# Attention values made once per batch and projected through Wo, in place of a folded Wv and Wo

## The diff under test

The fold of Wv and Wo is gone. The values `v` are made once per batch, in two halves of 512 columns (eight heads each), from the split context and a split Wv. A mix now gives the transposed output of a head, 64 rows: the 64 columns of `v` are the weights and the transposed probabilities move; even and odd heads write the lower and the upper half of a bank's partitions. The mixes of two steps (2n-1 and 2n) form a burst. VectorE copies the burst's bank to SBUF, and a second product with the matching 128 rows of Wo (fp32, unsplit, two per step) adds up the batch in `mixed_ps`. q, k and v products share banks 5 and 6 in a new order; GpSimd splits the second halves of Wk and Wq and all of Wv in the prologue, and the memsets for the padded Wo are gone. The transposed probabilities have four buffers for two. The routing starts at step 22 for 19, and the opening of the output banks for the first half moves behind the third unit.

```diff
-    QSTEP, KSTEP = [1, 2, 3, 5], [1, 3, 4, 5]
+    QSTEP, KSTEP = [0, 2, 4, 5], [1, 3, 5, 5]
+    QBANK, KBANK = [5, 6, 5, 5], [6, 5, 6, 6]
+    BURSTS = ALL_STEPS // 2 + 1
...
-        b_h = sb("b_h", [P, HEADS, D], F32R)
-        b_l = sb("b_l", [P, HEADS, D], F32R)
-        u = sb("u", [P, 2, HEADS, D])
+        wv_hl = sb("wv_hl", [P, 2, INNER], F32R)
+
+        v = sb("v", [P, 2, INNER])
...
+        heads_t = sb("heads_t", [P, 2, 2, 2, T])
...
+        def burst(n):
+
+            return [t for t in (2 * n - 1, 2 * n) if 0 <= t < ALL_STEPS]
+
+        def burst_parts(n):
+
+            parts = [(t + 1) % 2 for t in burst(n)]
+            return slice(parts[0], parts[-1] + 1)
...
-            def fold_high_part(dst, ps, k, n):
-                act.wait_ge(fold_made, 2 * n + 2)
-                nc.scalar.activation(dst[:, 4 * k:4 * k + 4, :].rearrange("p h d -> p (h d)"), ps[:], ACT.Copy).then_inc(fold_high, 1)
...
-            def take_u(t, s):
-                act.wait_ge(u_made, t + 1)
-                heads = slice(GH * (s % GROUPS), GH * (s % GROUPS + 1))
-                nc.scalar.activation(u[:, s // GROUPS % 2, heads, :].rearrange("p h d -> p (h d)"), u_ps[:], ACT.Copy).then_inc(u_ready, 1)
+                nc.scalar.activation(q_sb[:, 2 * j:2 * j + 2, :].rearrange("p c t -> p (c t)"), ps[:], ACT.Copy).then_inc(q_ready, 1)
+
+            def take_v(n):
+                act.wait_ge(v_made, n + 1)
+                bb, half = n // 2 % 2, n % 2
+                nc.scalar.activation(v[:, bb, half * HALF:(half + 1) * HALF], bank[5 + half][:], ACT.Copy).then_inc(v_ready, 1)
...
-                    take_u(t + 3, s + 3)
+                    exp(t + 3, s + 3)
                 if t == ROUTER_STEP - 2:
                     take_ln2(0)
                 if t == ROUTER_STEP + 6:
                     take_ln2(1)
-                if p < PAIRS - 1 and s in QSTEP:
-                    j = QSTEP.index(s)
-                    take_q(j, (p + 1) * UNITS + j)
-                if t + 3 < ALL_STEPS:
-                    exp(t + 3, s + 3)
+                if s == 1:
+                    take_v(4 * p + 2)
+                if s == 3:
+                    take_v(4 * p + 3)
+                if p < PAIRS - 1:
+                    if s in QSTEP:
+                        j = QSTEP.index(s)
+                        take_q(j, (p + 1) * UNITS + j, bank[QBANK[j]])
+                    if s == 6:
+                        take_v(4 * p + 4)
+                    if s == 7:
+                        take_v(4 * p + 5)
...
+            def take_v(n):
+                dve.wait_ge(v_made, n + 1)
+                bb, half = n // 2 % 2, n % 2
+                nc.vector.tensor_copy(v[:, bb, half * HALF:(half + 1) * HALF], bank[5 + half][:]).then_inc(v_ready, 1)
+
+            def take_heads(n):
+                parts = burst_parts(n)
+                dve.wait_ge(heads_made, n + 1)
+                nc.vector.tensor_copy(heads_t[:, n % 2, parts].rearrange("p a c t -> p (a c t)"),
+                                      heads_ps[:, parts.start * 2 * T:parts.stop * 2 * T]).then_inc(heads_ready, 1)
...
+                if t % 2 == 0:
+                    take_heads(t // 2)
+                if p < PAIRS - 1:
+                    if s % 2 == 1 and s < 7:
+                        take_k(s // 2, (p + 1) * UNITS + s // 2, bank[KBANK[s // 2]])
                 if s == 5:
+                    finish_batch(2 * p, 0, t - 2)
+                if s == 1 and p > 0:
+                    finish_batch(2 * p - 1, 1, t - 2)
+                if s == 5 and p < PAIRS - 1:
+                    take_k(3, (p + 1) * UNITS + 3, bank[KBANK[3]])
+                if s == 7:
                     norm_batch(2 * p, 0)
-                if s == 7 and p < PAIRS - 1:
-                    norm_batch(2 * p + 1, 1)
+                if s == 3 and p > 0:
+                    norm_batch(2 * p - 1, 1)
...
-            def fold(w, w_pad, k, ps):
-                for i in range(2):
-                    nc.tensor.matmul(ps[:, i * 2 * D:(i + 1) * 2 * D], w[:, 2 * k + i, :],
-                                     w_pad[:, 2 * k + i].rearrange("p o d -> p (o d)"), start=True, stop=True).then_inc(fold_made, 1)
...
-            def make_u(t, s, b, first=False):
-                if not first:
-                    pe.wait_ge(u_ready, t)
-                heads = slice(GH * (s % GROUPS), GH * (s % GROUPS + 1))
-                split_product(u_ps[:], ctx_hl[:, 0, b, :], ctx_hl[:, 1, b, :], b_h[:, heads, :].rearrange("p h d -> p (h d)"),
-                              b_l[:, heads, :].rearrange("p h d -> p (h d)")).then_inc(u_made, 1)
+            def make_v(n):
+                b, half = n // 2, n % 2
+                at = slice(half * HALF, (half + 1) * HALF)
+                split_product(bank[5 + half][:], ctx_hl[:, 0, b, :], ctx_hl[:, 1, b, :], wv_hl[:, 0, at], wv_hl[:, 1, at]).then_inc(v_made, 1)
...
-            def mix(t, s, p):
-                bb, g = s // GROUPS, s % GROUPS
-                pe.wait_ge(probs_t_ready, t + 1)
-                pe.wait_ge(u_ready, t + 1)
-                if g == 0:
-                    pe.wait_ge(mixed_free, 2 * p + bb + 1)
-                for i in range(GH):
-                    last = nc.tensor.matmul(mixed_ps[:, 0:D], probs_t[:, s % 2, i, :], u[:, bb, GH * g + i, :],
-                                            start=(g == 0 and i == 0), stop=(g == GROUPS - 1 and i == GH - 1))
+            def mix(n):
+
+
+                ts = burst(n)
+                last_t = ts[-1]
+                pe.wait_ge(probs_t_ready, last_t + 1)
+                pe.wait_ge(v_ready, last_t // 2 + 1)
+                if n > 0:
+                    pe.wait_ge(heads_ready, n)
+                for t in ts:
+                    bb, g, part = t // GROUPS % 2, t % GROUPS, (t + 1) % 2
+                    for c in range(2):
+                        for o in range(2):
+                            i = 2 * c + o
+                            rows = slice(HEAD_DIM * o, HEAD_DIM * (o + 1))
+                            head = GH * g + i
+                            last = nc.tensor.matmul(heads_ps[rows, (2 * part + c) * T:(2 * part + c + 1) * T],
+                                                    v[:, bb, head * HEAD_DIM:(head + 1) * HEAD_DIM], probs_t[:, t % 4, i, :], start=True, stop=True)
+                last.then_inc(heads_made, 1)
+
+            def project(t):
+
+                n, part, g = (t + 1) // 2, (t + 1) % 2, t % GROUPS
+                pe.wait_ge(heads_ready, n + 1)
+                if t == 0:
+                    pe.wait_ge(wo_loaded, 16)
+                if g == 0 and t > 0:
+                    pe.wait_ge(mixed_free, t // GROUPS)
+                for c in range(2):
+                    last = nc.tensor.matmul(mixed_ps[:, 0:D], heads_t[:, n % 2, part, c, :], wo_sb[:, 2 * g + c, :],
+                                            start=(g == 0 and c == 0), stop=(g == GROUPS - 1 and c == 1))
                 last.then_inc(mixed, 1)
...
-            make_k(0, 0, 0, True)
+            make_k(0, 0, bank[6])
             pe.wait_ge(wqk_low[0], 2)
             pe.wait_ge(ln1_low, 1)
-            make_q(0, 0, 0, True)
-            make_k(1, 0, 1)
-            make_q(1, 0, 1)
-            pe.wait_ge(vo_loaded[0], 48)
-            fold(wv_sb, wo_pad, 0, bank[2])
+            make_q(0, 0, bank[5])
+            make_k(1, 0, bank[7])
+            make_q(1, 0, bank[3])
+            pe.wait_ge(wqk_low[1], 1)
+            pe.wait_ge(k_ready, 1)
+            make_k(2, 0, bank[6])
             scores(0, 0, 0, True)
-            fold(wv_sb, wo_pad, 1, bank[3])
-            scores(1, 1, 0)
-            pe.wait_ge(wqk_low[1], 1)
-            make_k(2, 0, 2)
+            scores(1, 1, 0, True)
+            turn_ln1(1)
             pe.wait_ge(wqk_low[1], 2)
-            make_q(2, 0, 2)
-            pe.wait_ge(fold_low, 1)
-            make_u(0, 0, 0, True)
-            pe.wait_ge(vo_loaded[1], 48)
-            fold(wv_sb, wo_pad, 2, bank[2])
-            make_k(3, 0, 3)
-            make_q(3, 0, 3)
-            turn_ln1(1)
-            pe.wait_ge(fold_low, 2)
-            make_u(1, 1, 0)
-            fold(wv_sb, wo_pad, 3, bank[3])
+            make_q(2, 0, bank[2])
+            pe.wait_ge(k_ready, 2)
+            make_k(3, 0, bank[7])
+            pe.wait_ge(q_ready, 2)
+            make_q(3, 0, bank[3])
+            pe.wait_ge(wv_low, 1)
+            make_v(0)
             scores(2, 2, 0)
             scores(3, 3, 0)
-            pe.wait_ge(fold_low, 3)
             turn_probs(0, 0)
-            make_u(2, 2, 0)
-            pe.wait_ge(fold_low, 4)
-            make_u(3, 3, 0)
-            pe.wait_ge(mixed_free, 1)
+            pe.wait_ge(wv_low, 2)
+            make_v(1)
+            pe.wait_ge(ln1_low, 2)
             pe.wait_ge(rest_split, 1)
...
-                if t % 2 == 0 and t + LEAD < ALL_STEPS:
-                    for ahead in (LEAD, LEAD + 1):
```

(129 more changed lines are left out.)

122 lines of the change are left out of this document (52 added, 70 removed).

## The program it belongs to

```python
def _L0_xattn_ref(q, k, v, Wq, Wk, Wv, Wo, bo, mask):
    qh, kh, vh = split_heads(q @ Wq), split_heads(k @ Wk), split_heads(v @ Wv)
    dots = jnp.einsum('bhid,bhjd->bhij', qh, kh) * SCALE
    dots = jnp.where(mask[:, None, None, :], mask_value, dots)
    dots = jnp.where(causal[None, None, :, :], mask_value, dots)
    attn = jax.nn.softmax(dots, axis=-1)
    out = jnp.einsum('bhij,bhjd->bhid', attn, vh)
    return out.transpose(0, 2, 1, 3).reshape(b, n, h * d) @ Wo + bo

x = x + _L0_xattn_ref(_layernorm(x), ctx_1024, ctx_1024, Wq, Wk, Wv, Wo, bo, mask)
x = x + _L0_ffn_ref(_layernorm(x), gate_w, expert_bias, w1, w2, w3, sw1, sw2, sw3)
# _L0_ffn_ref: a shared SwiGLU expert plus 16 routed ones, weighted by a softmax over the top 4
```

## Where the time went without the edit

| | |
|---|---|
| median of 3 runs | 217.8 us (217.71 to 218.22) |
| profiled execution, its own time | 218.51 us |
| its span | 216.7 us |
| TensorE matmul busy (PE) | 201.5 us, 93% |
| TensorE weight load busy (PEld) | 170.2 us, 79% |
| VectorE (DVE) | 133.9 us, 62% |
| ScalarE (ACT) | 142.4 us, 66% |
| GpSimd (POOL) | 117.5 us, 54% |
| mean granted TensorE clock | 0.992 of full |

### Profiler output for the unedited kernel

The page is one execution under the profiler, slowest core; times in us unless marked ns, Lnnn a source line. Parts: engine busy times, 40 slices in busy tenths (PEclk is TensorE's granted clock), DMA queues, the critical chain, the costliest instruction groups (busy, mean ns, idle before and its releaser), DMA issues.

```text
span 216.7 us, 4181 instructions
## 1 busy us (share of the span) xinstructions
PE 201.5 (93%) x1331; PEld 170.2 (79%) x1331; DVE 133.9 (62%) x514; ACT 142.4 (66%) x426; POOL 117.5 (54%) x132
## 2 busy tenths in 40 slices
PE   6999589999999999999999989999787999999994
PEld 6777379988899997989987878777565888888882
DVE  2667625655652745628977172579987776666771
ACT  2476566797887968678789798453444555756561
POOL 6226035476696645725656378568263647566540
PEclk9999979999999999999999999999999999999999
DMA  5980790000000000000000390132200396341001
GB/s 176 273 174 0 233 373 17 0 0 0 5 2 3 2 0 3 2 0 3 0 3 3 103 280 13 48 118 106 98 22 0 87 261 180 118 146 42 0 3 48
DMA packets 11973, 15.95 MB, mean 74 GB/s; under 512 B 1168, under 2 KB 6928, under 8 KB 11952
## 3 DMA queue, kind: packets, MB, share of 16 engines
q1 hardware_dynamic: 11664, 15.29, 24.3%
q10 hardware_dynamic: 288, 0.39, 0.5%
HBM read 15.09 MB, written 0.59 MB: 72 GB/s over the span
## 4 chain that ended last, share of the span: by engine, by line
PE 67%; DVE 11%; ACT 9%; issue 2%; DVEq 0%
PE bank L874 12%; PE bank L950 11%; PE bank L875 11%; PE bank L876 10%; PE bank L930 7%; PE bank L940 6%; DVE bank L759 3%; ACT probs L449 3%; PE bank L1037 3%; PE bank L1036 3%; PE bank L1039 3%; DVE b_l L763 2%; ACT probs_t L470 2%; ACT u L442 2%; ACT b_h L489 1%
## 5 line engine op out<-in xcount | busy, mean ns | idle before, releaser
L404 POOL TENSOR_TENSOR ctx<-x_sb,gates_all 128x512 f32<-128x512 f32 x32 | 41.4, 1295 | 30.2 <-ACT x_sb L483 18.2
L339 POOL TENSOR_TENSOR probs<-probs,row_inv 128x512 f32<-128x512 f32 x32 | 33.4, 1044 | 44.9 <-DVE row_inv L637 44.8
L449 ACT ACTIVATE probs<-probs,row_min 128x128 f32<-128x128 f32 x128 | 49.5, 396 | 0.9 <-DVE row_min L628 0.9
L628 DVE CUSTOM_DVE_ANT_0 probs<-bank,bias 128x128 f32<-128x128 f32 x128 | 29.6, 287 | 16.1 <-PE bank L930 14.7
L950 PE MATMUL bank<-u,probs_t 128*128 128x128 f32 x256 | 35.5, 283 | 0.0
L763 DVE TENSOR_TENSOR b_l<-bank,b_h 128x512 fp32r<-128x512 f32 x34 | 23.4, 689 | 16.2 <-ACT b_h L489 16.0
L950 PEld LDWEIGHTS bank<-u,probs_t 128*128 128x128 f32 x256 | 32.1, 196 | 1.2 <-issue 0.2
L489 ACT ACTIVATE b_h<-bank 128x512 fp32r<-128x512 f32 x34 | 20.4, 599 | 18.2 <-DVE bank L759 16.4
L483 ACT ACTIVATE x_sb<-bank 128x512 f32<-128x512 f32 x34 | 20.3, 597 | 16.8 <-PE bank L876 16.7
L470 ACT ACTIVATE probs_t<-bank 128x512 f32<-128x512 f32 x32 | 19.0, 594 | 16.1 <-PE bank L940 16.1
L449 ACT ACTIVATION_READ_ACCUMULATOR probs<-probs,row_min 128x1 f32 x128 | 25.0, 196 | 0.0
(11 more groups left out here) (130 smaller groups left out, 426.0 us busy)
## 6 DMA issues: line engine op xcount, KB each, us to landing
gates_all<-gates_scratch SPq DMA_DIRECT2D x32, 256.0 KB, 3.5
w_raw<-experts SPq DMA_DIRECT2D x1, 3264.0 KB, 12.0
w_raw<-wq SPq DMA_DIRECT2D x2, 256.0 KB, 5.2
w_raw<-wv_t SPq DMA_DIRECT2D x2, 256.0 KB, 5.7
w_raw<-wo SPq DMA_DIRECT2D x4, 128.0 KB, 6.2
out_t<-normed_t SPq DMA_DIRECT2D x2, 256.0 KB, 2.9
x_sb<-x SPq DMA_DIRECT2D x2, 128.0 KB, 4.3
w_raw<-wk ACTq DMA_DIRECT2D x1, 256.0 KB, 4.9
```

The source lines that it names most:

```text
L339: nc.gpsimd.tensor_tensor(at, at, over(row_inv[:, s % 2], T), ALU.mult).then_inc(probs_ready, 1)
L404: nc.gpsimd.tensor_tensor(gated[:, k % 2, :], silu[:, k % 2, :], gates_all[:, g % RING, :], ALU.mult).then_inc(gated_done, 1)
L449: last = nc.scalar.activation(at, at, ACT.Exp, scale=-1.0, bias=row_min[:, s % 2, h:h + 1], accum_out=row_sum[:, s % 2, h:h + 1])
L628: last = nc.vector.tensor_tensor_reduce(out=probs[:, s % 4, h, :], in0=scores_ps[h % 2][:, (s % 2 * 2 + h // 2) * T:(s % 2 * 2 + h // 2 + ...
```

## Measured

Faster: a run takes 7.5% less time than it did.

The changed kernel takes 202.03 us, median of four executions (200.28 to 204.25), against 217.75 us (217.62 to 218.22) for the kernel before: a ratio of 0.9248, 95% interval 0.9187 to 0.9308.

The account below looks back on a forecast made before the run. The prediction took TensorE to set the pace where the change acts. It summed 217.8 - 8.3 (TensorE net) - 2 (prologue) + 1 (new waits) = 208.5 us, 8 times in 10 between 204 and 215 us.

Parts of the forecast that it names:

- the fold's 16 matmul passes with their evictions: Prologue: 16 folding passes go, 4.2 us busy, with four evictions and four subtractions; much was hidden, so counted as 2 us.
- TensorE sets the pace of the attention: Attention, 45 to 55 us: TensorE busy all 10 us, ScalarE 8.4, GpSimd 7.3, VectorE 5.8; waits run through TensorE almost alone.
- The overlap of the column halves: Mixes: if column halves overlap as row halves do, a step's mixes fall from 0.89 to 0.54 us, 11.2 us less.
- The net on TensorE, 8.3 us less over 32 steps: Attention: value products 11.2 us less, mixes 11.2 us less, projection through Wo 14.1 us more; net 8.3 us less.
- The microsecond of new waits between eviction and projection: Attention: new waits between eviction and projection take back about a microsecond of the gain.
- The last eight steps: End of attention: these steps lean on ScalarE's exponentials and give back less; no separate size given.
- The strongest way to the other side: Mixes: column halves run serially, mixes stay 0.89 us, TensorE 2.9 us more, handoffs exposed; about 219.5 us; slower given 0.12.

## Review

### Why the prediction was too cautious

**The main cause of the gain that was not foreseen is the prologue.** The forecast counted it as the fold's 16 matmul passes with their evictions, 4.2 us busy and mostly hidden, for 2 us. With the old attention loop and only a prologue like the new one (no fold, new order, a bank for each early product) the kernel took 208.84 us against 217.39: 8.5 us, of which 7.4 us are an earlier start of the loop and the rest is about what a dip of TensorE's granted clock costs, as told below. The step that failed is that term: it priced the busy time that goes and put the new order, and TensorE's waits for other engines, at nothing. Up to the first scores of the loop TensorE was busy for 23.1 us and idle for 6.1 us in the kernel before, and busy for 18.8 us and idle for 3.1 us with the new prologue alone: 4.4 us of busy time went in full, and 3.0 us of waiting with it. Of the old waits, 3.3 us lay between 20 and 28 us: 1.2 us before the fourth scores, until VectorE had masked the third, and 2.1 us before the last u product, until ScalarE had evicted the one before it, which it did only behind four exponentials.

The parts, each measured by itself: the fold left out of the kernel before brings the loop forward by 2.2 us (TensorE 4.0 us less busy, but 1.9 us more idle, so without the new order nearly half of it turns into waiting); a second bank for a single u product, with the fold kept, by 2.5 us; the old order put back into the changed kernel costs 2.3 to 2.8 us of its time. Their sum, 7.0 to 7.5 us, is near the 7.4 us by which the loop starts earlier under the new prologue. The parts were measured on different kernels, so that they add up this closely may be partly chance. The changed kernel's loop starts another 1.1 us earlier, at 20.8 us for 21.9, with two v products in place of four u products and TensorE 2.5 us less busy; this last part was not run by itself.

**The clock was left out.** The page of before showed granted clock below full in one stretch, and the forecast read nothing from it. After the idle stretch the kernel before ran at 0.68 of full clock between 28 and 32 us, between the levels of 1.2 and 2.4 GHz in the mean. There the scores and mixes at the start of the loop took 1.6 us more than at full clock. Executions of the kernel before at a mean clock of 1.00 took 216.2 to 216.9 us, those at 0.991 or 0.992 took 217.0 to 219.1 us, 1.3 us more in the mean. The Trainium skill, TensorE: Matmul & The Clock Gate, Part 1, says that the array is granted 1.2 GHz when it has been idle and 2.4 GHz when it has been busy. The trace of before fits this: TensorE was busy for only 1.91 of the 4 us ahead of the fall. But what sets off a dip stays open here. With the fold left out TensorE was busy for 2.31 of 4 us just ahead of the loop and the clock stayed full. With the second bank for a u product the clock fell at 160 us, behind 4 us with 1.99 us busy, and the kernel before has the same stretch, 1.99 of 4 us busy, with full clock behind it. The changed kernel still has such dips in some executions (mean clocks of 0.991 and 0.983), which is part of why its times spread from 200.3 to 204.3 us.

**That TensorE sets the pace of the attention was right.** After the change it is busy for 10.00 of 10 us in each window from 35 to 95 us. Before, it stood still for 1.2 of the 80 us from 35 to 115 us.

**The overlap of the column halves was right, its size slightly too small.** It was taken from the row halves of the scores, 0.068 us a pass. The burst's 16 passes take 1.02 us, 0.064 each. With all products of one half before all of the other the burst takes 1.51 us and the kernel 209.53 us, 7.5 us more by the medians and 6.6 us by the ratios to before. The forecast missed a second effect: even with the halves kept apart, a pass with 64 weight columns takes 0.094 us where a full one took 0.111. The Trainium skill, TensorE: Matmul & The Clock Gate, Part 3, says that outputs at different start partitions use different column groups and run at once, and its Part 2 that a weight load's time grows with its columns. The runs agree with the first (0.094 against 0.064 us) and, in direction, with the second (136 ns for 64 columns, 192 ns for 128; that is not in proportion).

**The net on TensorE, 8.3 us less over 32 steps, was nearly right in size, but not in its place.** By the passes as measured it is 11.2 (u) + 12.2 (mixes) - 14.1 (projection) = 9.3 us. Of this, 1.4 us lie in the prologue (six matmuls of 512 columns fewer). In the first 24 steps they are 7.9 us: 36 matmuls of 512 columns fewer (8.4 us), 24 steps of mixes at 0.89 us against 23 at 0.51 us (9.6 us less), and 23 steps of projections at 0.44 us (10.1 us more). Measured are 9.0 us between two profiles without a dip in the loop. The rest is waiting: the old loop left TensorE idle for 1.2 us of these 24 steps, in four waits for an eviction of u, and the new one for 0.05 us. The forecast had no term for that.

**The microsecond of new waits between eviction and projection did not come** in the first three pairs, where TensorE was idle for 0.05 us in all; the bursts and the other products fill the time. It does show in the last steps, where a projection waits 0.2 us for the heads' eviction at 106.1 us.

**The last eight steps had no gain to give.** The forecast spread the saving over all 32 steps, with a smaller one at the end. Counted by passes nothing is saved from step 24 on: six matmuls of 512 columns fewer (1.4 us), nine steps of new mixes against eight of old ones (4.6 us against 7.1 us), but nine steps of projections more (4.0 us). From there to the end the kernel before took 100.6 us and the changed one 101.6 us, with TensorE busy for 92.7 and 93.5 us. The time to the first silu is 1.4 us shorter, and from there to the end it is 85.9 us in place of 83.6. The loss lies in the first six of the 34 units: from the first silu to the sixth it is 15.7 us in place of 12.2, with TensorE busy for 14.2 us in place of 11.7, as 16 projection passes and the opening of the output bank (0.9 us) now stand among these units; 1.2 us of it is caught up by the ninth. GpSimd's wait of 3.6 us for the last batch's variance looked like the reason; with it moved the stretch from step 24 to the end shortened by 0.8 us, most of it not at the start of the experts but behind their twelfth unit, and the time stayed at 202.2 us. No run moved the opening or the projections.

**The strongest way to the other side did not happen**: it needed column halves that do not overlap, with mixes as long as the old ones. Even with the halves kept apart the kernel took 209.53 us, 4.5% less than before. The forecast had 219.5 us for that case (its own terms add up to 219.7), but a pass takes 0.094 us then and not 0.111, and the prologue's gain stays.

### What to carry to other kernels

Read a prologue by its chain, and not by its busy time alone: list where the busiest engine stands idle, and for each gap which in-order engine it waits for and what stands ahead of that work. One free bank moved the loop of this kernel by 2.5 us, a little more than leaving out all of the fold's work did. Work that is taken out in front of such a wait partly becomes waiting; here 4.0 us of it gave 2.2 us. An idle gap ahead of a dense loop may be paid a second time in the clock granted afterwards, as in one profile here, but not in each.

When a saving is counted by passes, count it stage by stage: here the last quarter of the steps had none.

Where a product needs only 64 output partitions, alternate the two halves in program order; the order of a loop nest alone was worth 6.6 to 7.5 us here.

### What the runs showed that was not expected

- A pass with 64 columns of weights is cheaper than one with 128 even with the halves kept apart: 0.094 against 0.111 us, with weight loads of 136 against 192 ns.
- In the changed kernel with the old order the granted clock stayed at 0.62, 0.50 and 0.60 over the 12 us from 20 us on, though TensorE was busy for 3.23 and 4.00 of 4 us in the later two windows. That execution took 207.43 us, others of the same kernel 203.9 to 204.6.
- Taking out 16 matmul passes, four evictions and four subtractions moved the loop by no more (2.2 us) than one bank did (2.5 us).
- A stretch in which TensorE was busy for 1.99 of 4 us was followed by a granted clock of 0.64 in one profile and by full clock in another.
